# The first block of a recommendation tower: eight tables looked up in fp32 from the tables as they came in, ahead of TensorE's loop

### What is the reference?

```python
e = jnp.stack([tbl_0[ids[:, 0]], tbl_1[ids[:, 1]], ..., tbl_25[ids[:, 25]]], axis=1)
sd = jnp.einsum('bfd,bd->bf', e, r_dense_features)
ss = jnp.einsum('bfd,bgd->bfg', e, e)
iu, ju = jnp.triu_indices(26, k=1)
z = jnp.concatenate([r_dense_features, sd, ss[:, iu, ju]], axis=1)
h = jnp.concatenate([z, r_dense_features], axis=1)
h = jnp.maximum(h @ W_top1 + b_top1, 0.0)    # 607 x 512
h = jnp.maximum(h @ W_top2 + b_top2, 0.0)    # 512 x 256
y = h @ W_top3                               # 256 x 1
```

### Which lines change?

Ahead of its loop TensorE multiplies an identity matrix in place of data 32 times, and then looks up the first block's pairs 0 to 3 with one fp32 multiplication for each chunk, from the tables as they came in, chunk by chunk as the comparisons are made. The raw tables have all ten places of their own: the places where the low parts will be, which VectorE overwrites one by one, each after its lookup. Their loads wait for nothing. Tables 8 and 9 are split first and looked up in fp32r in the first block too, and are no longer gathered there. The other low parts come later; the last ones use the PSUM banks of the lookups as a third place for ScalarE's copies. The weights have a place of their own and are loaded early. The first block's ids come into five places. The comparison (1, 2) is made after the features of tile 1 and not before those of tile 0.

```diff
-    NM0 = 8
-    PAIRS, PAIRS0 = NM // 2, NM0 // 2
-    RAW = 3
+    PAIRS = NM // 2
+    RAW_PAIRS = 4
 
     HOT = 3
 
-    RAW_AT = (0, 1, 2, 0, 1, 2, 0, 1, 2, 0)
-    LOW_AT = (0, 1, 0, 1, 0, 1, 0, 1, 1, 1)
-    RAW_COUNT = [RAW_AT[:j + 1].count(RAW_AT[j]) for j in range(NM)]
+    LOW_ORDER = (8, 9, 0, 1, 2, 3, 4, 5, 6, 7)
+    LOW_AT = (0, 1, 0, 1, 0, 1, 2, 1, 2, 1)
     order = slot_order(F)
-    assert PAIRS == 5 and PAIRS0 == 4 and ITEMS == 27
...
+        with nc.sbuf_tensor("table_raw", [P, NM, VC, D], fp32) as table_raw:
+            pass
         table_lo = sb("table_lo", [P, NM, VC, D], fp32r)
...
-        lk = [pb(f"lk{j}", [P, 2, BS]) for j in range(2)]
+        lk_banks = pb("lk", [P, 2, 2, BS])
+        lk = [lk_banks[:, j, :, :] for j in range(2)]
...
-        extra = [gram_i[:, 0:T * D // SLOT, :].rearrange("p g f -> p (g f)").rearrange("p (i d) -> p i d", i=T), last_rows]
+        IDB = IDP * (IDW + 1)
+        W2 = (ZC + 1) * N1
+        places = [gram_i[:, :, :].rearrange("p g f -> p (g f)")[:, 0:IDB], weights[:, W2:W2 + IDB],
+                  weights[:, W2 + IDB:W2 + 2 * IDB]]
+        first_idb = idb + [place.bitcast(int32).rearrange("p (r w) -> p r w", r=IDP) for place in places]
 
         def raw_table(j):
 
-            at = VC * D * RAW_AT[j]
-            return weights[:, at:at + VC * D]
-        def raw_slot_free(eng, j):
-            eng.wait_ge(hi_ok, j + 1)
-            eng.wait_ge(lo_ok, j + 1)
+            return table_raw[:, j, :, :].rearrange("p c d -> p (c d)")
...
+            def load_first_ids(q):
+                sp.dma_start(first_idb[q].rearrange("p r w -> p (r w)"), id_columns[0, q, :].partition_broadcast(P)
+                             ).then_inc(first_idb_in[q], 16)
             def load_ids(s, q):
                 n = pair_at[s, q]
-                if n >= 2:
-                    before, r = pair_order[n - 2]
-                    sp.wait_ge(onehot_ok[r % HOT], VC * made_with(before, r))
+                before, r = pair_order[n - 2] if n >= 2 else (0, n)
...
-            load_ids(0, 0)
+            load_first_ids(0)
             load_table(0)
             load_table(1)
             sp.dma_start(ids_sb[:, 1:N, :], ids_t[:, 1:N, :]).then_inc(ids_in, 16)
-            load_ids(0, 1)
-            load_table(2)
+            for q in range(1, PAIRS):
+                load_first_ids(q)
+                load_table(2 * q)
+                load_table(2 * q + 1)
             load_dense(0)
             load_dense(1)
+            sp.dma_start(w1s, W_top1[0:D, :]).then_inc(w1s_in, 16)
             sp.dma_start(w1d, W_top1[D + Z:D + Z + D, :]).then_inc(w1d_in, 16)
+            sp.dma_start(w1, W_top1[D:D + Z, :].rearrange("(k p) n -> p k n", p=ZK)).then_inc(w1_in, 16)
             with nc.allow_non_contiguous_dma(reason="a few hundred words, once"):
                 sp.dma_start(b1[:, :], b_top1.rearrange("(k p) -> p k", p=P)).then_inc(b1_in, 16)
             sp.dma_start(b2[:, :], b_top2.rearrange("(o n) -> o n", o=1)[0, :].partition_broadcast(P)).then_inc(last_in, 16)
             sp.dma_start(w3[:, :], W_top3.rearrange("n o -> o n")[0, :].partition_broadcast(P)).then_inc(last_in, 16)
-            for j in range(RAW, NM):
-                load_table(j)
-                if j == 3:
-                    load_ids(0, 2)
-                if j == 5:
-                    load_ids(0, 3)
-                if j == 8:
-                    load_ids(1, 2)
-            raw_slot_free(sp, 7)
-            sp.dma_start(w1s, W_top1[0:D, :]).then_inc(w1s_in, 16)
             load_ids(1, 0)
-            raw_slot_free(sp, 8)
+            load_ids(1, 1)
+            sp.wait_ge(onehot_ok[3 % HOT], VC * made_with(0, 3))
+            sp.wait_ge(onehot_ok[4 % HOT], VC * made_with(0, 4))
             sp.dma_start(w2, W_top2.rearrange("(k p) n -> p k n", p=P)).then_inc(w2_in, 16)
-            raw_slot_free(sp, 9)
-            sp.dma_start(w1, W_top1[D:D + Z, :].rearrange("(k p) n -> p k n", p=ZK)).then_inc(w1_in, 16)
-            load_ids(1, 1)
+            load_ids(1, 2)
             load_ids(1, 3)
             load_ids(1, 4)
...
+            def look_up_raw_pair(q):
+                if q != 1:
+                    pe.wait_ge(looked_copied, max(q - 1, 0) + 1)
+                for h in range(2):
+                    j = 2 * q + h
+                    pe.wait_ge(raw_in[j], 16)
+                    for c in range(VC):
+                        if h == 0:
+                            pe.wait_ge(onehot_ok[q % HOT], VC * (q // HOT) + c + 1)
+                        last_mm = pe.matmul(lk[q % 2][:, h, :], table_raw[:, j, c, :],
+                                            onehot[q % HOT][:, c, BS * h:BS * h + BS].bitcast(fp32),
+                                            start=(c == 0), stop=(c == VC - 1))
+                last_mm.then_inc(looked_up, 1)
...
-                pe.wait_ge(hi_ok, 2 * q + 2)
-                pe.wait_ge(lo_ok, 2 * q + 2)
+                pe.wait_ge(lo_ok, NM)
...
             def last_pair(s):
 
                 q = PAIRS - 1
                 pe.wait_ge(looked_copied, PAIRS * s + q)
-                with pe.If(s < 1):
-                    pe.wait_ge(extra_in, 16 * 2 * T)
-                    turn_extra(q, 0)
-                    turn_extra(q, 1).then_inc(looked_up, 1)
-                with pe.If(s > 0):
-                    pe.wait_ge(onehot_ok[q % HOT], VC * len(range(q % HOT, PAIRS, HOT)) * s + VC * (q // HOT + 1))
-                    pe.wait_ge(hi_ok, NM)
-                    pe.wait_ge(lo_ok, NM)
-                    look_up(q, 0)
-                    with pe.If(s % 2 > 0):
-                        pe.wait_ge(extra_in, 16 * s + 16 * (2 * T + 1))
-                        turn_extra(q, 1).then_inc(looked_up, 1)
-                    with pe.If(s % 2 < 1):
-                        look_up(q, 1).then_inc(looked_up, 1)
+                of_block = len(range(q % HOT, PAIRS, HOT))
+                pe.wait_ge(onehot_ok[q % HOT], VC * of_block * s + VC * (q // HOT + 1))
+                pe.wait_ge(hi_ok, NM)
+                pe.wait_ge(lo_ok, 2)
+                look_up(q, 0)
+                with pe.If(s % 2 > 0):
+                    pe.wait_ge(extra_in, 16 * s + 16)
+                    for i in range(T):
+                        last_mm = pe.transpose(lk[q % 2][:, 1, P * i:P * i + P], last_rows[:, i, :], ident[:, :])
+                    last_mm.then_inc(looked_up, 1)
+                with pe.If(s % 2 < 1):
+                    look_up(q, 1).then_inc(looked_up, 1)
...
             def any_block(s):
-                for q in range(PAIRS0):
-                    look_up_pair(s, q)
-                    if q == 0:
-                        with pe.If(s > 0):
+                with pe.If(s > 0):
+                    for q in range(RAW_PAIRS):
+                        look_up_pair(s, q)
+                        if q == 0:
                             turn_feats(T * s - 1, 1)
-                    else:
-                        turn(s, 0, q - 1)
+                        else:
+                            turn(s, 0, q - 1)
                 last_pair(s)
                 turn(s, 0, FILLS - 1)
...
                 turn(s, 1, 2)
+                pe.wait_ge(lo_ok, NM)
                 turn_feats(T * s, 0)
...
             pe.wait_ge(ident_ok, 1)
+            with pe.Fori(0, 8):
+                for j in range(QUAD):
+                    pe.transpose(tp[1][:, j, :], ident[:, :], ident[:, :])
+            for q in range(RAW_PAIRS):
+                look_up_raw_pair(q)
+                if q > 0:
+                    turn(0, 0, q - 1)
             with pe.Fori(0, S) as s:
                 any_block(s)
...
             def table_high(j):
-                act.wait_ge(raw_in[RAW_AT[j]], 16 * RAW_COUNT[j])
-                if j >= 2:
-                    act.wait_ge(lo_ok, j - 1 if j < NM0 else j)
-                act.activation(hi_for_low[LOW_AT[j]].bitcast(fp32r), raw_table(j), ACT.Copy).then_inc(hi_for_low_ok, 1)
+                act.wait_ge(raw_in[j], 16)
                 act.activation(table_hi[:, j, :, :].rearrange("p c d -> p (c d)"), raw_table(j),
                                ACT.Copy).then_inc(hi_ok, 1)
+            def high_for_low(n):
+                j, place = LOW_ORDER[n], LOW_AT[n]
+                last = max((m for m in range(n) if LOW_AT[m] == place), default=None)
+                if last is not None:
+                    act.wait_ge(lo_ok, last + 1)
+                act.activation(hi_for_low[place].bitcast(fp32r), raw_table(j), ACT.Copy).then_inc(hi_for_low_ok, 1)
...
-            table_high(0)
-            table_high(1)
-            table_high(2)
-            for q in range(PAIRS0):
-                for j in (2 * q + 3, 2 * q + 4):
-                    if j < NM0:
-                        table_high(j)
-                if q == 2:
-                    dense_out(0)
-                    dense_out(1)
-                if q == 3:
-                    table_high(8)
-                    table_high(9)
```

(132 more changed lines are left out.)

### Where does the old version spend its time?

One profiled execution on the slowest core, in us unless ns is written; L12 is line 12 of the kernel. 1 busy time (PEld: TensorE's weight loads), 2 busy tenths in 40 slices (PEclk: granted clock), 3 DMA queues, 4 the chain that ended last, 5 costly groups with the idle time before them and its releaser, 6 DMA issues.

```text
span 360.1 us, 14167 instructions
## 1 busy us (share of the span) xinstructions
PE 325.6 (90%) x6236; PEld 308.5 (86%) x6236; DVE 262.1 (73%) x500; ACT 112.9 (31%) x221; POOL 254.4 (71%) x275
## 2 busy tenths in 40 slices
PE   0467777999999999999999999999999999999996
PEld 0467767999889989999889989899889998899885
DVE  2999869599757958499767968399766977492221
ACT  2666712123312224123312224033312223023231
POOL 5777777777777777777777777777777777777400
PEclk9996959999999999999999999999999999999999
DMA  7975853334332441333332441334331433322100
GB/s 207 295 248 202 250 147 86 90 80 114 84 94 56 107 117 54 92 80 110 89 91 56 110 117 51 92 83 107 90 89 51 117 91 79 88 53 56 44 0 3
DMA packets 20381, 36.63 MB, mean 102 GB/s; under 512 B 6253, under 2 KB 9197, under 8 KB 20364
## 3 DMA queue, kind: packets, MB, share of 16 engines
q0 software_dynamic: 8576, 17.58, 19.1%
q1 hardware_dynamic: 11788, 18.85, 18.0%
HBM read 36.40 MB, written 0.01 MB: 101 GB/s over the span
## 4 chain that ended last, share of the span: by engine, by line
PE 82%; DVE 9%; ACT 3%; issue 3%; DMA 2%; SPq 0%; DVEq 0%
PE lk L354 17%; PE lk L356 17%; PE gm L403 15%; PE mx L426 13%; PE mx L436 8%; PE tp L391 7%; DVE onehot L591 6%; PE mx L421 4%; DVE table_lo L576 2%; ACT eT L502 2%; DMA idb<-in_id_columns_dram 1%; DMA weights<-in_tbl_dram 1%; PE mx L413 1%; ACT featsT L509 1%; DVE gram_i L596 0%
## 5 line engine op out<-in xcount | busy, mean ns | idle before, releaser
L329 POOL DMA_INDIRECT rows<-in_tbl_dram,ids_sb x256 | 242.3, 946 | 79.5 <-issue 77.1
L591 DVE TENSOR_SCALAR onehot<-idb,row_of 128x513 fp32r<-128x513 int32 x312 | 206.0, 741 | 24.5 <-PE lk L356 18.2
L354 PE MATMUL lk<-onehot,table_hi 128*128 128x256 f32 x592 | 149.7, 292 | 19.4 <-DVE table_lo L576 19.4
L356 PE MATMUL lk<-onehot,table_lo 128*128 128x256 f32 x592 | 145.5, 285 | 0.0
L354 PEld LDWEIGHTS lk<-onehot,table_hi 128*128 128x128 f32 x592 | 114.8, 194 | 20.2 <-issue 20.0
L356 PEld LDWEIGHTS lk<-onehot,table_lo 128*128 128x128 f32 x592 | 114.6, 194 | 0.2
L491 ACT ACTIVATE eT<-lk 128x512 f32<-128x512 f32 x40 | 26.7, 669 | 141.1 <-PE lk L356 135.6
L403 PE MATMUL gm<-eT 128*27 128x27 f32 x4096 | 54.1, 195 | 11.3 <-issue 4.5
L403 PEld LDWEIGHTS gm<-eT 128*27 128x27 f32 x4096 | 44.9, 105 | 20.8 <-issue 17.5
L596 DVE STREAM_TRANSPOSE gram_i<-gm 128x864 f32<-128x864 f32 x16 | 17.3, 1083 | 59.9 <-PE gm L403 59.9
L426 PE MATMUL mx<-featsT,weights 117*128 117x128 f32 x384 | 54.4, 278 | 1.0 <-ACT featsT L509 0.2
(11 more groups left out here) (33 smaller groups left out, 102.8 us busy)
## 6 DMA issues: line engine op xcount, KB each, us to landing
idb<-in_id_columns_dram SPq DMA_DIRECT2D x39, 258.0 KB
weights<-in_tbl_dram SPq DMA_DIRECT2D x10, 512.0 KB, 5.7
rows<-in_tbl_dram,ids_sb POOLq DMA_INDIRECT x256, 2.5
dT<-in_r_dense_features_dram SPq DMA_DIRECT2D x16, 64.0 KB
weights<-in_W_top_dram SPq DMA_DIRECT2D x1, 702.0 KB
weights<-in_W_top_dram SPq DMA_DIRECT2D x1, 512.0 KB
h1T<-in_W_top_dram SPq DMA_DIRECT2D x1, 256.0 KB, 8.7
weights<-in_W_top_dram SPq DMA_DIRECT2D x1, 256.0 KB, 3.6
```

The source lines that it names most:

```text
L329: pool.indirect_dma_start(rows[t % T][:, x - NM, :], None, tables[f], bass.IndirectOffsetOnAxis(ids_sb[:, t, f:f + 1], 0)).then_inc(rows_i ...
L354: pe.matmul(lk[q % 2][:, h, :], table_hi[:, j, c, :], onehot[q % HOT][:, c, BS * h:BS * h + BS], start=(c == 0), stop=False)
L356: last_mm = pe.matmul(lk[q % 2][:, h, :], table_lo[:, j, c, :], onehot[q % HOT][:, c, BS * h:BS * h + BS], start=False, stop=(c == VC - 1))
L591: dve.tensor_scalar(onehot[q % HOT][:, c, 0:IDP * IDW], idb[n % 2][:, :, 0:IDW], row_of[:, c:c + 1], None, ALU.is_equal).then_inc(onehot_o ...
```

### What were the times without the change?

| | before |
|---|---|
| time, median of 3 (lowest to highest) | 362.91 us (362.66 to 363.54) |
| time of the profiled execution | 362.42 us |
| its span in the trace | 360.1 us |
| TensorE matmul busy | 325.6 us, 90% |
| VectorE busy | 262.1 us, 73% |
| ScalarE busy | 112.9 us, 31% |
| GpSimd busy | 254.4 us, 71% |
| mean granted TensorE clock | 0.976 |

### Faster or slower?

Faster: a run takes 1.1% less time than it did.

| | before | after |
|---|---|---|
| time, median of 4 (lowest to highest) | 363.23 us (362.66 to 364.14) | 359.23 us (358.45 to 359.58) |
| ratio, 95% interval | | 0.9888 (0.9862 to 0.9913) |
| time of the profiled execution | 362.42 us | 358.95 us |
| its span | 360.1 us | 357.2 us |
| TensorE matmul busy | 325.6 us, 90% | 341.4 us, 96% |

The kernel became 4.0 us faster; in a later series 12 executions of the changed kernel had a median of 358.89 us against 362.70 us, a ratio of 0.9911 (0.9883 to 0.9940).

A forecast was written before the change was run, and what follows sets the result against it. The first block was taken as bound by VectorE's comparisons, then TensorE, ScalarE and VectorE in turn. Features 1 us later, about 1.5 us back from the clock: sum -0.5 us, so 362.5 us, range 359.8 to 367.0.

The forecast's parts named there:

- The price of an fp32 lookup: First block's lookups: 0.48 us for each fp32 multiplication with 256 columns; eight tables cost 31 us in place of 15.
- every us of TensorE ahead of the gram counts: First block, before the first gram: the low parts follow TensorE, so nothing absorbs time it loses there.
- the features would start 1 us later than before: First block after the first gram: features start near 51.3 us against 50.32, 1 us lost.
- The last low part: First block, VectorE: the last four low parts wait for ScalarE's copies, 1.22 us each, and are ready near 51.
- the issue wait in the gram stays at 2.5 us: First gram of the first block: 3.7 us of gram plus an issue wait of 2.5, ending at 51.5.
- the clock gives back 1.5 us: Multiplications after the first gram: TensorE arrives with a shorter gap, and full clock there gives back about 1.5 us.
- the end moves by what the first block gains: Whole kernel: TensorE is busy nearly throughout later blocks, so the end moves by the first block's gain or loss.
- the postponed comparison fits into VectorE's idle time in the second block: Second block: the comparison put off to it fits into VectorE's idle time there.
- The rival that was named: Early fp32 lookups: half clock doubles 0.48 us for some ten, or the issue wait grows: 367 us; chance of slower 0.35.

### Why the prediction missed: the fp32 lookups were priced too high

**The main cause of the gain.** In the first block TensorE now starts its lookups at 7.5 us (7.9 us in a second trace of the same kernel) instead of 14.1 us and goes on nearly without a break until 42.0 us. It no longer waits for the low parts: that had held its first lookup up to 14.1 us and cost 5.3 us in three later waits. The lookups of the eight tables cost it 27.6 us of work where about 15 us were needed before, and it reaches the first gram 0.6 us earlier all the same, at full clock; the median time at half clock per execution fell from 10.8 to 3.6 us. The early start was shown by taking it back: with the comparisons of each pair awaited whole, so that the lookups start at 11.6 us at full clock, the kernel took 361.35 us against 358.98. By the clocks of 50 executions before and 16 after, of the 3.2 us between the mean spans about 1.3 us stay at equal clock and about 1.8 us go with the half clock; that is a division by correlation and not by an experiment.

The early start isn't the whole of it. The change also brings the weights' loads forward, and with these two loads alone put back to where they were (near 41 us) the kernel took 361.45 us, 2.5 us more (1.5 us more without its three longest executions of twelve). Without the multiplications of an identity matrix that the change puts ahead of the lookups it took 360.21 us, 1.2 us more, which isn't clear of the spread. The three parts, taken back one at a time, cost 5.1 to 6.1 us together and the whole gain is 4.0 us, so they overlap. The prediction gave the earlier loads no term at all; by what they help stays open.

**The price of an fp32 lookup, the step that failed.** The prediction took 0.48 us for an fp32 multiplication with 256 columns, from eight records of the second layer that the chain gave 1.92 us, and so the end of the fourth pair at 40.4 and the first gram at 45.3. The trace after has 32 records (16 multiplications) in 6.91 us, 0.216 us a record and 0.43 us each, with the end of the fourth pair at 37.8 and the gram at 43.02. The 64 multiplications of the lookups were charged 31 us where 27.6 us are right. The row was badly chosen: in it the chain of waits gives the eighth record the time until the next block's first lookup. The same layer in the middle of a block of the kernel before had the right price, 1.73 / 8 = 0.216 us, in its chain of waits:

```profile
93.66 1.73 PE mx L436 x8
```

How much this mattered was measured: with 3.06 us of work put back on TensorE between the lookups and the loop, the gram started at 45.90 and the kernel took 361.81 us, inside the range given (359.8 to 367.0) and 0.7 us below the forecast of 362.5. The mechanism (TensorE's arrival at the gram sets the end) was right; this term was mis-sized by 3 us, of which 2.3 us reached the gram.

**That every us of TensorE ahead of the gram counts**, because the low parts follow it: right. 3.06 us of work cost 2.8 us.

**That the features would start 1 us later than before:** wrong, by the same term and by the issue wait. They were forecast for 51.3 and started at 48.32, 2.0 us earlier than before. The last low part did end right at the end of the gram (48.40 against 48.24), nearly as computed.

**That the issue wait in the gram stays at 2.5 us:** wrong. This wait, in which TensorE waits for nothing that the profile names, was 1.58 us in the trace after, 1.42 in the second trace of the same kernel, 1.55 with the 3.06 us of work put in, 1.52 with the late loads, 2.00 without the identity multiplications and 0.89 with the pairs' comparisons awaited whole. The DMA records of the traces show what it hangs on. In all eight traces it ends 1.34 to 1.43 us after a transfer of 16,384 bytes on an instruction queue has ended. Before, that transfer took 1.51 us and started 0.4 us ahead of the wait; after, 0.95 us and 0.8 us ahead. These two differences are the whole 1.0 us. Why the transfer took longer before isn't shown; with the weights loaded during the gram it took 0.97 us.

**That the clock gives back 1.5 us:** about right over many executions (1.8 us go with the half clock), and not as described. The prediction meant the multiplications after the gram; in the two profiled executions these took 15.7 us from the gram's end to the block's end both times; the clock fell after the gram in the kernel after too, for 3.4 us. Where it didn't fall, in the trace with the late loads, they took 13.4 us; 0.6 us of the difference are a shorter issue wait in the second gram (1.35 in place of 1.96 us). The division over the executions is no clean separation either: the half clock comes after waits, and part of the 0.2 us for each us may be the waits' own. The attempt to raise the clock in the kernel before, with identity multiplications in its gaps, took 365.73 us with longer issue waits, 4.9 us in the first gram in place of 2.54; it didn't test the clock.

**That the end moves by what the first block gains:** right for the medians, rough for one execution. The lead of 2.0 us at the first features was between 1.2 and 3.0 us in later blocks of the profiled executions.

**That the postponed comparison fits into VectorE's idle time in the second block:** nearly. There was no wait for it in the profiled execution after; in the second trace of the same kernel TensorE waited 0.60 us for the comparisons of the fifth pair:

```profile
80.31 0.39 PE L358 MATMUL lk<-onehot,table_hi 128*128 128x256 f32 x1 [0.60 <-DVE onehot L619]
```

With the late loads, in the fastest profiled execution, this wait was 0.69 us. VectorE's slack in the second block is nearly used up, so the next us saved on TensorE in the first block might not all be kept; that wasn't tested.

**The rival that was named** was half clock during early fp32 lookups. Such a slow start exists (1.8 us in the first two pairs, without the multiplications of the identity matrix) but the changed kernel has it during these multiplications, before its lookups: they take 5.45 us for 32 in its trace, where 28 more of them, put in at 37.7 us, took 3.06 us.

### What carries over to other kernels?

Work that costs nearly twice as much on an engine can still pay if that engine was waiting at the place; here its time at half clock fell as well. Take every part of a change back by itself, also the one that got no term in the sum, such as a load that moves. Take the price of an instruction from a long run of equal ones in the middle of a stage (32 records in 6.91 us), never from the last group ahead of another kind of work: the chain of waits books the time in between to the group. Before a filler is put into a loop to hold the clock up, count what its branches and instructions cost in the loop's first pass.

### What did the runs show of the hardware?

- One fp32 multiplication with 256 columns takes 0.43 us (two records of 0.216 us), one fp32r multiplication 0.12 us. The Trainium skill, "FP8 and Floating Point Precision", section "TensorE Precision Notes", says that true fp32 takes four passes through the array; the ratio of 3.7 here agrees roughly.
- A first stretch of work can run at half pace at a granted clock of 1.00. Without identity multiplications ahead, the first fp32 records from 7.6 to 12.8 us came 0.43 us apart, and 0.216 us apart later; in the kernel before, the first fp32r records came 0.21 us apart up to 17.7 us and 0.12 us after that. The mean granted clock doesn't contain this time.
- Executions of one kernel differ by 2 us or more with nothing changed (before: 361.02 to 364.25 us in one series), and the time at half clock differs along with them: 3.6 to 20.3 us before, 0 to 7.2 us after. So a single profiled execution can't tell apart two kernels that differ by 1 us; the late loads had the fastest profiled execution of all and a median 2.5 us above the changed kernel's (1.5 us without its three longest executions).
- Issue waits inside a gram of 0.9 to 3.2 us came in the first block only, 17 of them in the two grams of that block in the eight traces, and each ended 1.34 to 1.58 us after a transfer of 16,384 bytes on the instruction queue q8 had ended. The one of the trace after starts at 45.47, 0.8 us ahead of the wait at 46.24, and takes 0.95 us; the one at the wait at 47.34 of the trace before starts at 46.95 and takes 1.51 us. So the wait is the longer, the later the transfer starts and the longer it takes. Other such transfers in the first block brought no wait; that these belong to TensorE is inferred from the times. Later blocks, which repeat the loop's code, show neither such a transfer nor such a wait, but for one transfer near the end:

```profile
q8 instruction: 8, 0.13, 0.2%
```

The Trainium skill, "Runtime: NRT & Kernel Launch", section "Instruction fetch mechanics", says that the engines refill their instruction memory in blocks of 16 KiB and that a taken branch out of the window forces a fetch. The transfers' size agrees with the first, and the kernel before with loops and branches added, which had 4.9 us of such waits in its first gram, fits the second without showing it.
